# Three attentions and a token search: output biases added ahead, value projections of eight heads, compares in halves

## What was changed

The bias product leaves the output projections. Instead one product spreads the bias row over a bank at the start of the stage, and VectorE adds it to the whole residual in four wide instructions (times the gate in the head attentions). Value projections take 512 columns in every second step, and their copies 512 columns. In the token search the compare is made in two halves of eight batches, TensorE waits for each half, and the copy of the floor stands before the wait for the counts.

```diff
@@ -734,7 +734,7 @@
                 pool.tensor_copy(cs[:, p, :], col(k.ctxT, n)).then_inc(staged, 1)
                 if b.older_than(2):
-                    await_count(pool, v_projected, 4 * n - 4)
+                    await_count(pool, v_projected, 2 * n - 2)
                 pool.tensor_copy(cv[:, p, :], col(k.ctxT, n)).then_inc(v_staged, 1)
             sweep(pool, B, 2, 0, body, rolled=False)
@@ -742,6 +742,7 @@
             for w in (name, "bias"):
                 pe.wait_ge(k.loaded[w], 16)
+            pe.matmul(out_bank[:, 256:384], k.ones[0:1, :], bias_row, start=True, stop=True).then_inc(bias_spread, 1)
 
             def await_out_bank(at, in_slot=()):
@@ -759,7 +760,7 @@
                 m, (b, g), p = i.number, i.part(4), (i.offset // 4) % 2
                 await_count(pe, p_kept, m + 1)
-                await_count(pe, v_kept, m + 2 - g % 2)
+                await_count(pe, v_kept, m // 2 + 1)
                 if i.older_than(1):
                     await_count(pe, o_normed, m)
@@ -774,7 +775,7 @@
                 j = at(lag["project_v"])
                 if not j.before_first:
-                    await_count(pe, v_kept, j.reached())
+                    await_count(pe, v_kept, (j.reached() + 1) // 2)
                 for j in range(4):
                     last = pe.transpose(qkt_bank[:, j * 128:(j + 1) * 128],
@@ -814,10 +815,9 @@
                 await_count(pe, o_kept, i.number + 1)
                 y = out_bank[:, 256:384]
-                pe.matmul(y, k.ones[0:1, :], bias_row, start=True, stop=False)
                 for j in range(8):
                     last = pe.matmul(y, oT[:, p, j * 128:(j + 1) * 128], wo[:, j * 128:(j + 1) * 128],
-                                     start=False, stop=j == 7)
+                                     start=j == 0, stop=j == 7)
                 last.then_inc(y_done, 1)
 
@@ -827,8 +827,8 @@
                     await_count(pe, qk_kept, j.reached())
                 if i.older_than(1):
-                    await_count(pe, v_kept, m)
-                pe.matmul(qkt_bank[:, 0:256], cv[:, p, :], wv[:, g * 256:(g + 1) * 256], start=True,
+                    await_count(pe, v_kept, m // 2)
+                pe.matmul(qkt_bank[:, :], cv[:, p, :], wv[:, g * 256:(g + 2) * 256], start=True,
                           stop=True).then_inc(v_projected, 1)
 
@@ -867,7 +867,7 @@
                 if at(lag["values"]).alive:
                     values(at(lag["values"]))
-                if at(lag["project_v"]).alive:
+                if at(lag["project_v"]).alive and at(lag["project_v"]).offset % 2 == 0:
                     project_v(at(lag["project_v"]), at)
                 if at(lag["out"]).ends_batch:
@@ -934,13 +934,13 @@
             def keep_v(i):
                 m, (b, g), p = i.number, i.part(4), (i.offset // 4) % 2
-                await_count(act, v_projected, m + 1)
+                await_count(act, v_projected, m // 2 + 1)
                 if g == 0 and i.older_than(8):
                     await_count(act, weighted, 4 * b - 4)
                 if isinstance(m, int) and m < 4:
                     act.wait_ge(cleared, 1)
-                act.activation(va[:, p, 4 * g:4 * g + 4, 0:W],
-                               qkt_bank[:, 0:256].rearrange("p (h w) -> p h w", h=4),
+                act.activation(va[:, p, 4 * g:4 * g + 8, 0:W],
+                               qkt_bank[:, :].rearrange("p (h w) -> p h w", h=8),
                                ACT.Copy).then_inc(v_kept, 1)
 
@@ -973,6 +973,14 @@
         @block.vector
         def _(dve):
+            dve.wait_ge(bias_spread, 1)
+            for q in range(4):
+                x = k.X[:, q * 512:(q + 1) * 512].rearrange("p (b d) -> p b d", b=4)
+                dve.scalar_tensor_tensor(out=x, in0=out_bank[:, 256:384].unsqueeze(1).to_broadcast([128, 4, D]),
+                                         scalar=k.tg[:, gate:gate + 1], in1=x, op0=ALU.mult,
+                                         op1=ALU.add).then_inc(biased, 1)
+            dve.wait_ge(biased, 4)
+
             def head_sums(i):
                 await_count(dve, squared, i.number + 1)
@@ -1127,14 +1135,16 @@
                                       ALU.bitwise_or).then_inc(listed, 1)
                     await_count(dve, listed, r + 1)
-                    dve.tensor_tensor(above[:, :, :, :], k.logits[:, :, :].unsqueeze(2).to_broadcast([128, B, TRIED, E]),
-                                      cand[:, 1:, :].bitcast(F32).unsqueeze(1).to_broadcast([128, B, TRIED, E]),
-                                      ALU.is_ge).then_inc(compared, 1)
+                    for half in (slice(0, B // 2), slice(B // 2, B)):
+                        dve.tensor_tensor(above[:, half, :, :],
+                                          k.logits[:, half, :].unsqueeze(2).to_broadcast([128, B // 2, TRIED, E]),
+                                          cand[:, 1:, :].bitcast(F32).unsqueeze(1).to_broadcast([128, B // 2, TRIED, E]),
+                                          ALU.is_ge).then_inc(compared, 1)
+                    dve.tensor_copy(met[:, 0, :], cand[:, 0, :].bitcast(F32)).then_inc(listed_floor, 1)
                     await_count(dve, counted, r + 1)
                     dve.scalar_tensor_tensor(out=met[:, 1:, :], in0=k.ps[0][:, 0:TRIED * E].rearrange(
                         "p (j e) -> p j e", e=E), scalar=CAP - 0.5, in1=cand[:, 1:, :].bitcast(F32),
                         op0=ALU.is_ge, op1=ALU.mult).then_inc(chain, 1)
-                    dve.tensor_copy(met[:, 0, :], cand[:, 0, :].bitcast(F32)).then_inc(listed_floor, 1)
                     await_count(dve, chain, r * SHORT + 3)
                     await_count(dve, listed_floor, r + 1)
@@ -1818,7 +1829,7 @@
         on, oT = sb("on", [128, D]), sb("oT", [128, D])
         r1, stats, out = sb("r1", [128, D]), sb("stats", [128, 8]), sb("out", [128, 2, D])
-        staged, cleared = sem("staged"), sem("cleared")
+        staged, cleared, bias_spread, biased = sem("staged"), sem("cleared"), sem("bias_spread"), sem("biased")
         projected, qkv_kept, k_spread = sem("projected"), sem("qkv_kept"), sem("k_spread")
         scored, maxed, subtracted, exped = sem("scored"), sem("maxed"), sem("subtracted"), sem("exped")
@@ -1855,6 +1866,7 @@
             for w in ("w3", "bias3", "small3"):
                 pe.wait_ge(k.loaded[w], 16)
+            pe.matmul(side_bank[:, 128:256], k.ones[0:1, :], k.bias3[0:1, :], start=True, stop=True).then_inc(bias_spread, 1)
 
             def body(at):
@@ -1915,8 +1927,7 @@
                     b = batch_of(i)
                     await_count(pe, o_kept, b.number + 1)
-                    pe.matmul(side_bank[:, 128:256], k.ones[0:1, :], k.bias3[0:1, :], start=True, stop=False)
-                    pe.matmul(side_bank[:, 128:256], oT[:, :], k.w3[:, 384:512], start=False,
+                    pe.matmul(side_bank[:, 128:256], oT[:, :], k.w3[:, 384:512], start=True,
                               stop=True).then_inc(y_done, 1)
             sweep(pe, G, 8, TURN_OUT, body)
@@ -1972,6 +1983,13 @@
         @block.vector
         def _(dve):
+            dve.wait_ge(bias_spread, 1)
+            for q in range(4):
+                x = k.XN[:, q * 512:(q + 1) * 512].rearrange("p (b d) -> p b d", b=4)
+                dve.tensor_tensor(x, x, side_bank[:, 128:256].unsqueeze(1).to_broadcast([128, 4, D]),
+                                  ALU.add).then_inc(biased, 1)
+            dve.wait_ge(biased, 4)
+
             def body(at):
                 i = at(SCORE)
                 if i.alive:
```

More of the change, by code:

```diff
@@ L717, in stage_head_attention @@
         inverted, o_normed, o_turned, o_kept = sem("inverted"), sem("o_normed"), sem("o_turned"), sem("o_kept")
-        y_done = sem("y_done")
+        y_done, bias_spread, biased = sem("y_done"), sem("bias_spread"), sem("biased")
         norm = Norm(nc, ctx, name, k)
@@ L1180, in _ @@
                 for r in range(ROUNDS):
-                    pe.wait_ge(compared, r + 1)
                     for b in range(B):
+                        if b % (B // 2) == 0:
+                            pe.wait_ge(compared, 2 * r + 1 + b // (B // 2))
                         last = pe.matmul(k.ps[0][:, 0:TRIED * E], ones_bf[:, :],
```

## The computation

```python
# attention of layer 1 (16 heads of 64, q and k normalised per head; layer 2 alike, with a key mask instead)
v = (context @ Wv.T).reshape(B, SK, 16, 64).transpose(0, 2, 1, 3)
...
out = out.transpose(0, 2, 1, 3).reshape(B, SQ, 16 * 64)
x = x + tanh(g_xattn[1]) * (out @ Wu.T + bu)
# expert choice of layer 1: each of 8 experts takes its 256 likeliest tokens of 2048
G_t, idx_t = jax.lax.top_k(softmax(xf @ Wr + br).T, 256)
# attention inside the last feed-forward block (16 heads of 8)
attn_out = ctx @ Wo + bo
out1 = _layernorm(x + attn_out, ln1_g, ln1_b)
```

## Baseline

| | |
|---|---|
| median of 3 runs | 1589.17 us (1586.18 to 1589.51) |
| profiled execution: its own time | 1589.34 us |
| its span in the trace | 1587.6 us |
| granted TensorE clock, mean | 0.924 |
| busy over the span: TensorE / VectorE / ScalarE / GpSimd | 1382.5 / 839.1 / 728.7 / 147.1 us |

### One profiled run, no edit

The page is one execution under the profiler, slowest core; times in us unless marked ns, Lnnn a source line. Parts: engine busy times, 40 slices in busy tenths (PEclk is TensorE's granted clock), DMA queues, the critical chain, the costliest instruction groups (busy, mean ns, idle before and its releaser), DMA issues. The chain is left out here.

```text
span 1587.6 us, 27487 instructions
## 1 busy us (share of the span) xinstructions
PE 1382.5 (87%) x9061; PEld 1082.9 (68%) x9061; DVE 839.1 (53%) x2258; ACT 728.7 (46%) x1657; POOL 147.1 (9%) x256
## 2 busy tenths in 40 slices
PE   6765799999996799789999997984699996999995
PEld 5642477777775387579999986973477773666764
DVE  4549676677662554635555543447677762122224
ACT  4331677777762402245555552442355542333333
POOL 1010000000001000000000002005244421000000
PEclk9869899999996999879999997995699996999998
DMA  8000000000000000000000004002000000000000
GB/s 330 1 1 0 1 1 1 2 1 1 1 1 1 1 1 0 1 1 2 1 1 1 1 2 105 16 1 106 0 1 1 0 1 1 1 1 1 0 1 27
DMA packets 6429, 24.55 MB, mean 15 GB/s; under 512 B 797, under 2 KB 1311, under 8 KB 5418
## 3 DMA queue, kind: packets, MB, share of 16 engines
q1 hardware_dynamic: 6314, 23.03, 4.2%
HBM read 21.98 MB, written 1.05 MB: 15 GB/s over the span
## 5 line engine op out<-in xcount | busy, mean ns | idle before, releaser
L1306 DVE SCALAR_TENSOR_TENSOR XN<-bank,gate,XN 128x128 f32<-128x128 f32 x256 | 89.8, 351 | 224.7 <-PE bank L1270 222.2
L1286 ACT ACTIVATE e_hidden<-bank,small 128x512 f32<-128x512 f32 x152 | 104.4, 687 | 214.5 <-PE bank L1258 214.4
L766 PE MATMUL bank<-a_va,a_pT 128*128 128x65 f32 x1024 | 130.3, 270 | 0.7 <-ACT a_pT L933 0.6
L1011 DVE TENSOR_REDUCE a_mx<-bank 128x4 f32<-128x512 f32 x128 | 87.9, 686 | 80.0 <-PE bank L806 79.7
L1270 PEld LDWEIGHTS bank<-attention_weights,e_hidden 128*128 128x128 f32 x1024 | 119.2, 192 | 14.8 <-issue 14.8
L766 PEld LDWEIGHTS bank<-a_va,a_pT 128*128 128x128 f32 x1024 | 125.2, 193 | 2.5 <-ACT a_pT L933 1.1
L1258 PE MATMUL bank<-XNT,attention_weights 128*128 128x512 f32 x256 | 121.2, 606 | 1.2 <-PEq L541 1.2
L1270 PE MATMUL bank<-attention_weights,e_hidden 128*128 128x128 f32 x1024 | 119.3, 275 | 0.0
L831 PE MATMUL bank<-attention_weights,a_cv 128*128 128x256 f32 x256 | 84.4, 411 | 15.0 <-issue 15.0
L933 ACT ACTIVATE a_pT<-bank 128x512 f32<-128x512 f32 x128 | 76.1, 595 | 41.9 <-PE bank L840 39.2
L1019 DVE TENSOR_TENSOR a_shifted<-bank,a_mx 128x512 f32<-128x512 f32 x128 | 88.3, 690 | 3.4
(11 more groups left out here) (351 smaller groups left out, 2709.9 us busy)
## 6 DMA issues: line engine op xcount, KB each, us to landing
attention_weights<-in_a SPq DMA_DIRECT2D x2, 2048.0 KB, 11.8
mod_ring<-in_mod_weights SPq DMA_DIRECT2D x4, 576.0 KB
ctx_both<-in_ctx SPq DMA_DIRECT2D x1, 2048.0 KB, 9.5
attention_weights<-in_up SPq DMA_DIRECT2D x1, 2048.0 KB, 7.7
attention_weights<-in_down SPq DMA_DIRECT2D x1, 2048.0 KB, 13.7
down<-in_down SPq DMA_DIRECT2D x1, 1536.0 KB, 18.3
down<-in_mod_weights SPq DMA_DIRECT2D x2, 576.0 KB
X<-in_x SPq DMA_DIRECT2D x4, 256.0 KB, 3.9
```

Source lines behind the costliest of these rows:

```text
L766: last = pe.matmul(value_bank[:, j * (W + 1):(j + 1) * (W + 1)], pT[:, i.slot(2), j * 128:(j + 1) * 128], va[:, p, g // 2 * 8 + 2 * j + g ...
L1011: dve.tensor_reduce(mx[:, i.slot(2), :], score_bank[i.slot(2)][:, :].rearrange("p (h s) -> p h s", h=4), AX.X, ALU.max).then_inc(maxed, 1)
L1286: act.activation(hidden[0:rows, p, f, :], up_bank_of(i, f)[0:rows, :], function, bias=up_bias(g, f)).then_inc(hidden_ready, 1)
L1306: dve.scalar_tensor_tensor(out=total, in0=down_bank[j][:, e * D:(e + 1) * D], scalar=gate_column(k, 4 * q + j, g * per_group + e), in1=tot ...
```

## On the chip

Faster: a run takes 1.6% less time than it did.

The changed kernel takes 1562.9 us (median of six runs, 1561.37 to 1564.1) against 1589.06 us before: 26.2 us less, ratio 0.9839, interval 0.9827 to 0.9852. The profiled execution has a span of 1559.6 us for 1587.6 before.

The account below looks back on a forecast made before the run. TensorE was taken to bound the three attentions; -18 (bias) -8 -4 (values) -2.5 (search) +4 (additions) = -28.5 us gave about 1561 us, range 1550 to 1575.

Parts of the forecast that it names:

- the one-row bias product: Output projections of three attentions: 0.42 us from its start to the next product, 48 times, 20 us, counted as about 18.
- two thirds of it in the last block's attention: Third attention: other waits are close behind the bias product, so only two thirds of its time counts.
- The value projections: Both head attentions: one 512-column product for two of 256 saves 0.12 x 64 = 8 us, plus 4 in the first.
- an idle 0.42 us: First head attention, steps without scores: the wait goes with the value product, 32 x 0.42 = 13 us, 4 counted.
- a product taken from a full engine comes off the end: Three attentions: TensorE is busy 95.4 to 100 of 100 us, so time taken from it mostly shortens the kernel.
- the wider copies on ScalarE: Head attentions: 64 wider evictions could each hold TensorE some 0.69 us, returning 44 us, 1605 us; slower given 0.03.
- The token search: Ten search rounds: first eight products hide behind the second compare, copy off the chain; 0.25 us each, 2.5 us saved.
- The added work: Ahead of each attention: four wide VectorE additions, some 0.7 us each, partly hidden; 1 to 2 us each, 4 in all.

## Afterwards

### Why the forecast time was right while several of its terms were wrong

**The main cause is the one-row bias product, and it was undersized.** The forecast took the distance from its start to the next product, 0.42 us, for 16 batches in each of three attentions, and only two thirds of it in the last block's attention, where other waits were thought to be close behind: 18 us, less 4 us for the additions that replace it, so 14 us net. With this part of the change alone, bias products gone and additions made, the kernel takes 26.7 us less (1562.39 us for 1589.13), which is all that the whole change brings (26.2 us). The term was wrong because it looked at one distance: in the second head attention the product before the bias was late too (0.58 us to it for 0.49) and the products behind it took longer (2.05 us for 1.95), so that a batch lost 0.61 us. In the last block's attention it lost 0.60 us, and no other wait took any of it back: that stage fell by 9.4 us, where two thirds had been counted, 4.5 us. In the first head attention it was 0.41 us, since a wait for ScalarE's copy stood ahead of it and stayed. 16 x (0.61 + 0.60 + 0.41) = 26 us, about what was measured.

**What in it cost the time is the change of rows, more than the product.** With the same product given 128 rows instead of one (which leaves the bias out of the result), and so as many products as before, the kernel took 1570.58 us: 18.6 of the 26.7 us went by that alone. From the value product to the next transposes a batch of the second head attention took 2.89 us with one row, 2.49 with 128 and 2.28 without the product.

The Trainium skill, "TensorEngine Tiling (Array Packing)", section "Tiling Modes", says that changing the tiling mode drains TensorE. This agrees with the 0.40 us a batch between one row and 128 rows; that a one-row product counts as a tile of few rows is my reading, and no trace names the mode. A smaller cost of the same kind shows where scores, products of 64 rows, follow transposes of 128 in the first head attention: 0.53 us pass from the transposes to the scores, and 0.44 where a product of 128 rows comes next.

**The value projections were oversized: forecast -12 us, measured about nothing.** The forecast had 8 us for one product of 512 columns instead of two of 256, and 4 us for an idle 0.42 us that steps without scores had in the first head attention. Two old products keep TensorE for 0.98 us and a new one for 0.91, so the pair is worth 0.07 us and not the 0.12 that the forecast took from the difference of two lengths; and in the step that ends a batch the old product stood in a gap of the first head attention that ScalarE's copy of the turned outputs sets anyway, 2.39 us from the turn of the outputs to the first output product with and without it. In the second there was no idle time to lose, and a new wait of 0.15 us for that copy came in. Beside the other two parts the first head attention gained 5.5 us and the second lost 3.0, and the kernel without the wider projections takes 1563.25 us, beside 1562.9 with them. The step that failed is that a product taken from a full engine comes off the end: in every fourth step it came off a gap. With the wider projections only where they gain, in the first head attention, the median was 1560.53 us; its interval overlaps that of the change as it is.

**A slower kernel was possible, by another way than the one named.** The forecast named the wider copies on ScalarE, which could hold TensorE's next transposes and cost 44 us. In the first head attention of the changed kernel TensorE waited for them once, 0.2 us. But the wider value projections alone do make the kernel slower, 1597.61 us for 1589.13. In the first head attention TensorE then waits 1.17 us in each batch for the turned outputs and makes the one-row product behind the wait, and after nine of the first 13 waits the granted clock falls to 1.2 GHz for a short while. Such a batch takes 20.8 to 20.9 us and one without the fall 19.2, where the kernel before took 19.44. So the projections are worth 0.24 us a batch there as well, and the clock takes some 1.6 us back nine times; over the stage it was 0.93 for 0.98. In the whole change the bias product is gone, and behind the same wait the clock stays at 1.00. Up to the end of this stage the two kernels differ only by the bias part, so its products and additions decide whether the clock falls; that it is the one-row product was not tried by itself.

**The token search was oversized in its own rounds: forecast -2.5 us, measured about -1.** Two half compares take 1.16 us for 1.09, each with a fixed share. From the third round on a round took 3.13 us before; now it takes 2.98 where TensorE is free for the first half of the counts, and 3.07 where it is still at products of the expert part. The forecast had 0.25 us for every round. The move of the copy gained 0.02 us of this: the reduction starts 0.38 us after the pick instead of 0.40. From first to last count the rounds took 29.3 for 29.7 us with the search part alone and 28.5 for 30.1 beside the bias part; most of that spread is the second round, which took 3.6 to 4.3 us in the different kernels. With the search part alone the kernel took 3.9 us less, 3.1 of them in the unchanged second head attention, where the granted clock was higher at both ends (0.85 for 0.82 in the first 40 us, 0.91 for 0.74 in the last 20); on top of the bias part it brought nothing that can be told.

The Trainium skill, "VectorE: DVE Perf Modes", section "The TRN2 errata — SBUF-src ops pay a fixed extra latency per instruction", has a fixed term of about 150 cycles at 0.96 GHz for an operation. That is 156 ns. The trace agrees: 1092 ns for 896 elements and 622 ns for 448 leave 152 ns for none.

**The added work was oversized: forecast +4 us, about 1 shows.** In the last block's attention VectorE makes the four additions in 2.48 us and then still waits 2.36 us for its first scores. From the normalisation ahead of a stage to its first work it is now 0.1 us longer there, 0.2 in the second head attention, and 0.6 in the first (VectorE's first reduction after 9.10 us instead of 8.51). The stretches between the three attentions are 0.3 to 2.5 us longer in all in the kernels with the bias part, but the clock differs there too, so that is not the price of the additions.

So the time came out within 2 us of the forecast of 1561 us by luck, because errors of opposite sign met: some 13 us too little for the bias part with its additions, 12 too much for the values and 1 or 2 too much for the search. The mechanism was right for the largest term, a one-row product that costs TensorE more than its columns, and the sizes were not.

### What to carry to other kernels

A product with one row, put into a stream of products with 128 rows, costs far more than its columns: compare the whole stretch around it, from the product ahead to the one behind the group, with a step that lacks it. Before counting the time of an instruction as won on a full engine, look whether it stands in front of a wait that would simply grow, here the one for ScalarE's copy of the turned outputs, 1.17 us once the product was gone. Time each part of a composite change by itself: here one of three parts brought all, and one of the others alone made the kernel slower.

### What the runs showed that was not expected

- One row between products of 128: 0.40 us for each occurrence in the second head attention beside the same product with 128 rows (2.89 and 2.49 us a stretch), of which only 0.19 us is in the product's own distance to the next (0.42 and 0.23 us).
- A wait of 1.17 us in each batch of the first head attention went with falls of the granted clock to 1.2 GHz, after nine of 13 waits, where the one-row product followed it, and with none where no such product did. A batch with a fall took 1.6 us longer than one without.
- The same code of the second head attention took 289.5 and 286.4 us in two kernels that differ only in the search before it. The batches between its ends took the same 16.73 us, and the clock granted in its last 20 us was 0.74 and 0.91. A gain of a few us in this kernel can be of that kind.
